# Folding the flag counts of the first adjacency layer from 13 blocks to 7 on VectorE

### What does this kernel compute?

```python
h = relu(layernorm(x))
x = x + concat([h, adj @ (h @ neigh_W.T) / (adj.sum(1) + 1)]) @ lin_W.T      # layer 0
h = relu(layernorm(x))
filt = tanh(adj * adj) * (adj > 0)                                           # layer 1
vals, idx = top_k(filt, 700)                  # a row with at most 700 entries keeps them all
x = x + relu(new_adj(vals, idx) @ (tanh(h @ W_proj + b_proj) @ W_gcn) + b_gcn)
```

### Which lines change?

Once the flags of both halves are added, VectorE adds blocks 7 to 12 onto blocks 0 to 5 in place (768 columns, bf16); block 6 stays as it is. `count` then takes 7 products of a tile where it took 13. The new addition waits for the one before it on a semaphore of its own.

```diff
+FLAGS = (HB + 1) // 2
...
                     nc.vector.scalar_tensor_tensor(out=NZ[:, 1, :], in0=raw_of(p, k, 1), scalar=0.0, in1=NZ[:, 0, :],
-                                                   op0=ALU.is_gt, op1=ALU.add).then_inc(nz_ready, 1)
+                                                   op0=ALU.is_gt, op1=ALU.add).then_inc(nz_added, 1)
+                    dve.wait_ge(nz_added, k.t + 1)
+                    kept, more = NZ[:, 1, 0:(HB - FLAGS) * P], NZ[:, 1, FLAGS * P:HB * P]
+                    nc.vector.tensor_tensor(kept, kept, more, ALU.add).then_inc(nz_ready, 1)
...
                     pe.wait_ge(nz_ready, 2 * k.t + 2)
-                    for j in range(HB):
+                    for j in range(FLAGS):
                         mm = nc.tensor.matmul(pcnt[k.s][:, 0:2], NZ[:, 1, j * P:(j + 1) * P], ONEB[:, :],
-                                              start=j == 0, stop=j == HB - 1)
+                                              start=j == 0, stop=j == FLAGS - 1)
                     mm.then_inc(nz_used, 1)
```

More of the change, by code:

```diff
@@ L251, in build @@
         hi_ready, lo_ready, hi_used, lo_used = sem("hi_ready"), sem("lo_ready"), sem("hi_used"), sem("lo_used")
-        nz_ready, nz_used = sem("nz_ready"), sem("nz_used")
+        nz_ready, nz_added, nz_used = sem("nz_ready"), sem("nz_added"), sem("nz_used")
         sq_ready, th_ready = sem("sq_ready"), sem("th_ready")
```

### What did one profiled run look like?

One profiled execution on the slowest core, in us unless ns is written; L12 is line 12 of the kernel. 1 busy time (PEld: TensorE's weight loads), 2 busy tenths in 40 slices (PEclk: granted clock), 3 DMA queues, 4 the chain that ended last, 5 costly groups with the idle time before them and its releaser, 6 DMA issues.

```text
span 2238.6 us, 42716 instructions
## 1 busy us (share of the span) xinstructions
PE 2217.5 (99%) x13735; PEld 1962.7 (88%) x13735; DVE 1717.0 (77%) x3452; ACT 880.2 (39%) x1148; POOL 302.3 (14%) x357
## 2 busy tenths in 40 slices
PE   9999999999999999999999999999999999999998
PEld 6999998999988888888888888888888888888887
DVE  7878778999876666666667767677777777778887
ACT  6444447777720000000013444444444444443432
POOL 5000002555500000000000000000000000002221
PEclk9999999999999999999999999999999999999999
DMA  4544443555310000000103554555455545456664
GB/s 142 178 152 152 152 148 117 173 174 179 120 45 15 20 10 19 10 19 10 71 0 111 171 190 165 195 167 174 162 180 175 165 162 172 163 180 221 216 211 137
DMA packets 66173, 292.29 MB, mean 131 GB/s; under 512 B 7344, under 2 KB 24112, under 8 KB 66096
## 3 DMA queue, kind: packets, MB, share of 16 engines
q1 hardware_dynamic: 55408, 281.60, 38.0%
q10 hardware_dynamic: 10688, 9.83, 1.3%
HBM read 284.59 MB, written 6.82 MB: 130 GB/s over the span
## 4 chain that ended last, share of the span: by engine, by line
PE 95%; DVE 3%; issue 1%; ACT 1%; DMA 0%; POOL 0%; ACTq 0%; DVEq 0%; POOLq 0%
PE bank L1449 31%; PE bank L1483 27%; PE bank L1494 20%; PE bank L1479 7%; PE bank L1480 7%; PE bank L1535 1%; DVE LO L981 1%; PE bank L1509 0%; PE bank L1603 0%; PE bank L1564 0%; DVE RAW L973 0%; DMA R<-in_lin_wt 0%; ACT H L699 0%; DVE H L1112 0%; DVE RAWX L973 0%
## 5 line engine op out<-in xcount | busy, mean ns | idle before, releaser
L1449 PE MATMUL bank<-EHI,H 128*128 128x512 f32 x1664 | 521.1, 394 | 0.5 <-DVE ELO L1294 0.5
L1304 DVE SCALAR_TENSOR_TENSOR ACC<-bank,NODE,ACC 128x256 f32<-128x256 f32 x806 | 353.5, 480 | 176.4 <-PE bank L1449 160.7
L1449 PEld LDWEIGHTS bank<-EHI,H 128*128 128x128 f32 x1664 | 312.6, 188 | 74.1 <-DVE ACC L1304 1.0
L568 POOL TENSOR_TENSOR RSTD<-VE,HALF 128x1 f32 (+1 forms) x130 | 130.4, 1003 | 1782.6 <-DVE VE L1029 1782.6
L1494 PE MATMUL bank<-H,LO 128*128 128x256 f32 (+1 forms) x2704 | 359.0, 283 | 0.3 <-DVE LO L981 0.3
L1494 PEld LDWEIGHTS bank<-H,LO 128*128 128x128 f32 x2704 | 339.0, 189 | 5.3 <-DVE LO L981 0.8
L1483 PE MATMUL bank<-H,HI 128*128 128x512 f32 x1352 | 333.7, 396 | 0.7 <-DVE H L1119 0.7
L1483 PE MATMUL bank<-LOW_HIGH,HI 128*128 128x512 f32 x1352 | 331.0, 394 | 0.7 <-DVE LOW_HIGH L1119 0.7
L606 ACT ACTIVATE HI<-RAW 128x1664 fp32r<-128x1664 f32 x156 | 248.5, 1593 | 209.0 <-PE bank L1483 132.5
L1449 PE MATMUL bank<-ELO,H 128*128 128x512 f32 x832 | 327.3, 393 | 0.0
L1479 PE MATMUL bank<-H,HI 128*128 128x258 f32 (+1 forms) x1326 | 325.1, 286 | 0.5 <-ACT HI L606 0.5
(11 more groups left out here) (178 smaller groups left out, 2549.2 us busy)
## 6 DMA issues: line engine op xcount, KB each, us to landing
RAW<-in_adjb SPq DMA_DIRECT2D x156, 832.0 KB, 4.5
RAWX<-in_adjb SPq DMA_DIRECT2D x52, 832.0 KB, 4.4
RAWY<-in_adjb SPq DMA_DIRECT2D x52, 832.0 KB, 4.6
RAWZ<-in_adjb SPq DMA_DIRECT2D x52, 832.0 KB, 4.5
EW<-in_e_w SPq DMA_DIRECT2D x16, 512.0 KB, 3.5
adj_top<-X ACTq DMA_DIRECT2D x26, 128.0 KB, 4.4
XL<-adj_top SPq DMA_DIRECT2D x26, 128.0 KB, 4.2
out<-XL ACTq DMA_DIRECT2D x26, 128.0 KB, 2.5
```

Of the source, the lines that this page charges most:

```text
L568: nc.gpsimd.tensor_tensor(column(RSTD, k.t), column(VE, k.t), HALF[:, 0:1], ALU.pow).then_inc(rstd_done, 1)
L1304: nc.vector.scalar_tensor_tensor(out=ACC[:, t, :], in0=source, scalar=column(NODE[:, t, :], 2 * i + k), in1=ACC[:, t, :], op0=ALU.mult, op ...
L1449: mm = nc.tensor.matmul(psum, lhs(l, a), rhs(r, a), start=a == 0 and i == 0, stop=a == C - 1 and i == 2)
```

### How long did it take before?

| What | Value |
|---|---|
| Median of 3 runs | 2245.58 us |
| Profiled execution, time | 2240.39 us |
| Profiled execution, span | 2238.6 us |
| TensorE (PE) busy | 2217.5 us, 99% |
| Weight loads (PEld) busy | 1962.7 us, 88% |
| VectorE (DVE) busy | 1717.0 us, 77% |
| ScalarE (ACT) busy | 880.2 us, 39% |
| GpSimd (POOL) busy | 302.3 us, 14% |
| Granted TensorE clock | 0.999 of full speed |
| Share of TensorE in the chain that ended last | 95% |

### What did the forecast say?

TensorE was taken to bound layer 0. Waits of 7.5 us plus 1.3 us at the layer's start, less 4 us for removed products, made 5 us slower: 2250.5 us, range 2245 to 2257.

### What happened to the run time?

The edit hardly moved the run time (+0.24%).

The kernel after takes 2250.74 us (median of 21 runs, 2246.05 to 2252.27) where the kernel before takes 2245.45 us (median of 21 runs, 2240.26 to 2247.92). The ratio is 1.0024, 95% interval 1.0017 to 1.003: slower by 4 to 7 us.

A forecast was written before the change was run, and what follows sets the result against it.

The forecast's parts named there:

- the six products a tile lie on the path and are worth 4 us: TensorE, layer 0: six fewer counting products of 0.026 us in each of 26 tiles give back 0.15 us a tile, 4 us.
- VectorE's idle time does not help: VectorE, each second step: the addition stands between flag addition and HTLOP, where no time is idle; slack to TensorE's load 0.19 us.
- HTLOP comes 0.62 us later: VectorE, ahead of HTLOP: the addition takes 0.47 us and its wait for the addition before it about 0.15 us more.
- The rate: New addition, 768 columns: the faster flag operation's rate (1021 ns for 1664) gives 0.47 us, the slower's 0.87 us; faster taken.
- TensorE stands still for 0.6 us each time: TensorE, first product that waits for HTLOP: it stands still about 0.6 us, 12 times, 7.5 us in all.
- bring the deadline 0.15 us forward: TensorE, each second step: fewer counting products before the wait let it arrive 0.15 us earlier, using up nearly all the slack.
- the start of the layer costs 1.3 us more: Start of layer 0, where VectorE has no idle time: two or three delays pile up, 1.3 us more.
- The sum: Whole kernel: 7.5 us of waits plus 1.3 us at the layer's start less 4 us of products, 5 us slower.

### Why was the prediction right?

The main cause: the addition on VectorE stands directly ahead of HTLOP, the remainder of the turned features, for which TensorE waits in each second tile of layer 0. Before, HTLOP ended 0.19 us ahead of the load that waits for it, of which the signal takes 0.05 us (in the kernel after, HTLOP ends at 229.87 and the load starts at 229.92); now TensorE's weight loads stand still for 0.66 us each time, ten times between 114 and 323 us, and longer at the start of the layer. With the same additions moved behind HTLOP the kernel took 2242.5 us, where it takes 2250.74 us with them ahead of it, and the waits between 100 and 320 us, the steady part of the layer, were gone.

- **That the six products a tile lie on the path and are worth 4 us** was right. With 7 products and no addition, layer 0 was 3.7 us shorter and the kernel 4 us faster (ratio 0.9982).

- **That VectorE's idle time does not help, as HTLOP follows the flags without a gap,** was right. VectorE was busy 175.88 of 220 us in the steady part; an engine with a fifth of its time free set the end at this place. With the addition in the even tiles alone, where VectorE waits for ScalarE ahead of HTLOP, a pair of tiles took 22.59 us, 0.16 us less than before the change; with it in all tiles a pair takes 23.14 us.

- **That HTLOP comes 0.62 us later** was right: behind the start of the flag addition, the operation ahead of it, it comes 0.59 us later (2.39 us, before 1.80 us). The prediction had made this up of 0.47 us for the new addition, in proportion to a flag operation of 1664 columns, and 0.15 us for its wait for the operation before it. By the starts, these are 0.47 us (the addition starts at 228.98 and HTLOP at 229.45) and 0.12 us: behind the flag addition HTLOP started after 1.80 us, and the new addition, which must wait, starts after 1.92 us. That 0.47 us fits is in part luck. The record of the addition is 0.56 us long, and HTLOP starts 0.09 us before it ends. The proportion left out this overlap, and also what an operation costs however short it is (copies of a single column take 0.15 us in this trace), and the two nearly cancel. The rate was chosen rightly: without that fixed part, as an estimate, 0.41 us for 768 columns is 0.53 ns a column, as in the faster flag operation ((1.02 - 0.15) / 1664 = 0.52 ns) and half of the (1.88 - 0.15) / 1664 = 1.04 ns of the flag addition. The Trainium skill, VectorE: DVE Perf Modes, section "Side-by-side: where the cycles go for N=2048 bf16", gives a bf16 tensor_tensor two elements a cycle of 0.96 GHz, with 8 cycles to fill the pipe and some 150 cycles of start. The trace agrees: an estimate by that page for 768 columns is (384 + 8 + 150) / 0.96 = 565 ns, and the row has 558 ns.

- **That TensorE stands still for 0.6 us each time** was right: 0.66 us, in ten of the twelve cases; the first wait is 2.08 us and the last 0.17 us. That the removed products of the same step bring the deadline 0.15 us forward was right too: with all 13 products kept beside the addition, the wait was 0.51 us. In every second tile the saving was therefore worth nothing: it came ahead of a wait and lengthened it.

- **That the start of the layer costs 1.3 us more** was the one term that was mis-sized. There TensorE waited 1.07 us for the folded flags of an early tile and 2.08 us for the first HTLOP, where it had waited 0.2 us. The first HTLOP is one of the twelve waits already priced at about 0.6 us, so that the start costs some 2.3 us on top of them. VectorE was busy 37.1 of the 40 us from 56 to 96 us before the change, so that the delay of each addition can be handed on to the next; this was not traced step by step. Here it is the added work that costs and not its place alone: with the additions behind HTLOP, waits of 1.3 and 1.2 us remained.

- **The sum.** Predicted: 7.5 + 1.3 - 4 = 5 us. The products gave back 3.7 us with the addition left out. In the trace of the change, TensorE's waits in layer 0 are 9.6 us longer than before up to 345 us, and 9.8 us with the last one: 9.8 - 3.7 = 6.1 us, of the 6.3 us by which the layer is longer. The median moved by 5.3 us; one profile of each kernel cannot say where the difference of 1 us comes from.

### What carries over to other kernels?

To move work to an engine with idle time, find what stands behind the new instruction in that engine's order, and how much slack the consumer of that has; the mean busy share tells nothing of it. A saving on the bound engine that lies ahead of such a wait only makes the wait longer. Where the new work has no urgent consumer, put it behind the instruction that has one; where the engine has hardly any idle time, as at the start of this layer, even that does not make it free.

### What did the runs show of the hardware that was not expected?

- The counting products cost far less than the length of their records: each record is 163 ns long, and the chip starts one each 0.34 us / 13 = 26 ns, with new weights for each. With 7 of them, the removal was worth that same distance: 3.7 us / 156 = 24 ns a product.
- On VectorE, too, the record is not the price. An operation that need not wait starts before the record of the one ahead has ended: HTLOP 0.09 us before the end of the addition. One that waits for the operation ahead starts after it: the addition 0.04 us after the end of the flag addition. The wait on the neighbour costs some 0.12 us by the starts (1.92 us in place of 1.80 us).
- The start of the kernel varies by some us between the profiled executions. The profile of the kernel after shows a mean granted clock of 0.79 between 16 and 24 us, that of the kernel before 1.00, although the change touches nothing there. The row after:

```profile
16.00:24.00 8.00, 8.00 (x33) 6.20 (x32) 5.29 (x22) 4.09 (x10) 5.17 (x20) 0.79 1.01 368
```

The columns are the stretch in us, busy us and instructions of PE, PEld, DVE, ACT and POOL, the granted clock, the DMA share and GB/s. TensorE's two levels are 1.2 and 2.4 GHz; for part of this stretch it was at the lower. In the 8 us ahead of it, TensorE was busy 5.28 us in the kernel after and 5.30 us in the kernel before. Between 16 and 24 us the clock was 0.79 with the addition behind HTLOP, 0.83 with it in the even tiles alone, 0.86 with the products removed alone, and 1.00 with the addition alone; the first products of layer 0 start at 59.2, 57.5, 57.2 and 55.6 us. The two go together in all six profiles, but that the clock alone sets the start is not shown, and what sets off the dip was not tried. For this reason the layers are compared from their own first product, and not by the spans.
